# Attention inputs: fp32r halves, rests kept in PSUM, second part on ScalarE, normalisation on GpSimd, the next chunk's turn between query and key products

### What is the reference?

```python
def _layernorm(x, axis=-1, eps=1e-05):
    m = jnp.mean(x, axis=axis, keepdims=True)
    v = jnp.var(x, axis=axis, keepdims=True)
    return (x - m) / jnp.sqrt(v + eps)

def _L0_attn_ref(x, Wq, Wk, Wv, Wo):       # x (4, 1024, 256), 16 heads of 16
    q = (x @ Wq).reshape(B, T, H, Dh)
    k = (x @ Wk).reshape(B, T, H, Dh)
    v = (x @ Wv).reshape(B, T, H, Dh)
    ...                                    # causal scores, softmax, out @ Wo

x = x + 0.5 * _L0_ffn_ref(_layernorm(x), ...)
x = x + _L0_attn_ref(_layernorm(x), ...)   # its q, k, v: the stage that changes
x = x + 0.5 * _L0_ffn_ref(_layernorm(x), ...)
x = x + 0.5 * _L1_ffn_ref(_layernorm(x), ...)
x = x + _L1_attn_ref(_layernorm(x), ...)
x = x + 0.5 * _L1_ffn_ref(_layernorm(x), ...)
```

### Which lines change?

The normalised chunk and the three weights are each split into a high half, rounded to fp32r by a copy on ScalarE, and a low half, the remainder in fp32r. Each f32 product becomes three fp32r products (low weight by high input, high by high, high by low). The low half of the input is made on VectorE, that of the weights on GpSimd. The first rest of a query or key tile is written back over the product in PSUM; part 2 is copied from it by ScalarE, part 3 is the subtraction of part 2, written to bf16 directly. VectorE computes mean and variance two chunks ahead, and GpSimd applies them in two passes with broadcast operands. The turn of the next chunk comes after the two query products. The parts have a copy for even and one for odd chunks.

```diff
@@ -1145,35 +1145,42 @@
         TQ = 4
-        xnT = sb("xnT", [P, 2, KD, CH])
+        weight_hi = {n: sb(n + "_hi", list(w[n].shape), R32) for n in w}
+        weight_lo = {n: sb(n + "_lo", list(w[n].shape), R32) for n in w}
+        xnT_hi = sb("xnT_hi", [P, 2, KD, CH], R32)
+        xnT_lo = sb("xnT_lo", [P, 2, KD, CH], R32)
...
-        rest = sb("rest", [P, 2, 2, CH])
-        parts = sb("parts", [P, TQ, 3, CH], BF16)
+        parts = sb("parts", [P, 2, TQ, 3, CH], BF16)
...
@@ -1187,6 +1194,8 @@
                 for t in range(CT):
                     last = dve.bn_stats(stats[:, t, :], x[:, tiles(c, t), :].rearrange("p a d -> p (a d)"))
                 last.then_inc(s_stat, 1)
+                if not (isinstance(c, int) and c == 0):
+                    dve.wait_ge(s_xn, c)
                 dve.wait_ge(s_stat, c + 1)
...
@@ -1194,60 +1203,90 @@
                 last.then_inc(s_mv, 1)
                 dve.wait_ge(s_mv, 2 * c + 2)
                 dve.tensor_scalar(var_eps[:, :], mean_var[:, :, 1], EPS, None, ALU.add).then_inc(s_var, 1)
-                dve.wait_ge(s_rstd, c + 1)
-                if not (isinstance(c, int) and c == 0):
-                    dve.wait_ge(s_T, c * KD)
-                for t in range(CT):
-                    last = dve.tensor_scalar(xn[:, t, :], x[:, tiles(c, t), :].rearrange("p a d -> p (a d)"),
-                                             mean_var[:, t, 0:1], rstd[:, t:t + 1], ALU.subtract, ALU.mult)
-                last.then_inc(s_xn, 1)
-
-            def split(c, m):
-                base = c * TQ * 3 + 3 * m
+
+            def low_half(c, par, k):
+                dve.wait_ge(s_hi, c * KD + k + 1)
+                if not (isinstance(c, int) and c <= 1):
+                    dve.wait_ge(s_v, 2 * (c - 1))
+                dve.tensor_tensor(xnT_lo[:, par, k, :], half[:, k, :], xnT_hi[:, par, k, :], ALU.subtract).then_inc(s_lo, 1)
+
+            def rest_of(c, par, m):
                 dve.wait_ge(s_p1, c * TQ + m + 1)
-                dve.tensor_tensor(rest[:, m % 2, 0, :], qk[:, m, :], parts[:, m, 0, :], ALU.subtract).then_inc(chain, 1)
-                dve.wait_ge(chain, base + 1)
-                dve.tensor_copy(parts[:, m, 1, :], rest[:, m % 2, 0, :]).then_inc(chain, 1)
-                dve.wait_ge(chain, base + 2)
-                dve.tensor_tensor(rest[:, m % 2, 1, :], rest[:, m % 2, 0, :], parts[:, m, 1, :], ALU.subtract).then_inc(chain, 1)
-                dve.wait_ge(chain, base + 3)
-                dve.tensor_copy(parts[:, m, 2, :], rest[:, m % 2, 1, :]).then_inc(s_parts, 1)
-
-            def chunk(c, par, last=False):
-                split(c, 0)
+                dve.tensor_tensor(qk[:, m, :], qk[:, m, :], parts[:, par, m, 0, :], ALU.subtract).then_inc(s_rest, 1)
+
+            def part3(c, par, m):
+                dve.wait_ge(s_p2, c * TQ + m + 1)
+                dve.tensor_tensor(parts[:, par, m, 2, :], qk[:, m, :], parts[:, par, m, 1, :], ALU.subtract).then_inc(s_parts, 1)
+
+            def chunk(c, par, norm_ahead=True, last=False):
+                rest_of(c, par, 0)
+                rest_of(c, par, 1)
+                part3(c, par, 0)
                 if not last:
-                    norm(c + 1)
-                for m in range(1, TQ):
-                    split(c, m)
+                    for k in range(KD):
+                        low_half(c + 1, 1 - par, k)
+                part3(c, par, 1)
+                rest_of(c, par, 2)
+                if norm_ahead:
+                    norm(c + 2)
+                part3(c, par, 2)
+                rest_of(c, par, 3)
+                part3(c, par, 3)
 
             norm(0)
+            norm(1)
+            for k in range(KD):
+                low_half(0, 0, k)
             chunk(0, 0)
-            with dve.Fori(0, CHUNKS // 2 - 1) as pair:
+            with dve.Fori(0, CHUNKS // 2 - 2) as pair:
                 c = pair * 2 + 1
                 chunk(c, 1)
                 chunk(c + 1, 0)
-            chunk(CHUNKS - 1, 1, last=True)
+            chunk(CHUNKS - 3, 1)
+            chunk(CHUNKS - 2, 0, norm_ahead=False)
+            chunk(CHUNKS - 1, 1, norm_ahead=False, last=True)
 
         @block.gpsimd
         def _(pool):
             pool.memset(v_pad[:, :, :, :, :], 1.0).then_inc(s_pads, 1)
-            with pool.Fori(0, CHUNKS) as c:
+
+            def norm_apply(c):
+                wide = lambda v: v.rearrange("p (t a) -> p t a", a=1).broadcast_to([P, CT, D])
                 pool.wait_ge(s_var, c + 1)
                 pool.tensor_tensor(rstd[:, :], var_eps[:, :], const["minus_half"][:, 0:CT], ALU.pow).then_inc(s_rstd, 1)
+                if not (isinstance(c, int) and c == 0):
+                    pool.wait_ge(s_T, c * KD)
+                pool.tensor_tensor(xn[:, :, :], x[:, tiles(c, 0, CT), :], wide(mean_var[:, :, 0]), ALU.subtract).then_inc(s_centred, 1)
+                pool.wait_ge(s_rstd, c + 1)
+                pool.wait_ge(s_centred, c + 1)
+                pool.tensor_tensor(xn[:, :, :], xn[:, :, :], wide(rstd[:, :]), ALU.mult).then_inc(s_xn, 1)
+
+            norm_apply(0)
+            for n, name in enumerate(("wq", "wk", "wv")):
+                if name == "wv":
+                    norm_apply(1)
+                pool.wait_ge(s_whi, n + 1)
+                pool.tensor_tensor(weight_lo[name][:, :, :], weight[name][:, :, :], weight_hi[name][:, :, :], ALU.subtract).then_inc(s_wlo, 1)
+            with pool.Fori(2, CHUNKS) as c:
+                norm_apply(c)
 
         @block.scalar
         def _(act):
-            def keep_half(c, par, k):
+            def high_half(c, par, k):
                 act.wait_ge(s_T, c * KD + k + 1)
                 if not (isinstance(c, int) and c <= 1):
                     act.wait_ge(s_v, 2 * (c - 1))
-                act.activation(xnT[:, par, k, :], half[:, k, :], ACT.Copy).then_inc(s_Tc, 1)
-
-            def part1(c, m):
+                act.activation(xnT_hi[:, par, k, :], half[:, k, :], ACT.Copy).then_inc(s_hi, 1)
+
+            def part1(c, par, m):
                 act.wait_ge(s_qk, c * TQ + m + 1)
-                if not (isinstance(c, int) and c == 0):
-                    act.wait_ge(s_st[m], 16 * PARTS * c)
-                act.activation(parts[:, m, 0, :], qk[:, m, :], ACT.Copy).then_inc(s_p1, 1)
+                if not (isinstance(c, int) and c <= 1):
+                    act.wait_ge(s_st[par][m], 16 * PARTS * (c // 2))
+                act.activation(parts[:, par, m, 0, :], qk[:, m, :], ACT.Copy).then_inc(s_p1, 1)
+
+            def part2(c, par, m):
+                act.wait_ge(s_rest, c * TQ + m + 1)
+                act.activation(parts[:, par, m, 1, :], qk[:, m, :], ACT.Copy).then_inc(s_p2, 1)
 
             def keep_v(c, par, r):
                 act.wait_ge(s_v, 2 * c + r + 1)
@@ -1256,19 +1295,30 @@
                 act.activation(v_pad[:, par, 2 * r:2 * r + 2, :, 0:DH],
                                v_ps[:, r, :, :].rearrange("p a (h d) -> p a h d", d=DH), ACT.Copy).then_inc(s_pad, 1)
 
-            def chunk(c, par, last=False):
-                for m in range(TQ):
-                    part1(c, m)
-                keep_v(c, par, 0)
+            def chunk(c, par, first=False, last=False):
+                part1(c, par, 0)
+                part1(c, par, 1)
+                part2(c, par, 0)
                 if not last:
                     for k in range(KD):
-                        keep_half(c + 1, 1 - par, k)
+                        high_half(c + 1, 1 - par, k)
+                part2(c, par, 1)
+                part1(c, par, 2)
+                part2(c, par, 2)
+                part1(c, par, 3)
+                part2(c, par, 3)
+                if first:
+                    act.wait_ge(s_pads, 1)
+                keep_v(c, par, 0)
                 keep_v(c, par, 1)
 
-            act.wait_ge(s_pads, 1)
-            for k in range(KD):
-                keep_half(0, 0, k)
-            chunk(0, 0)
+            for name in ("wq", "wk", "wv"):
+                act.wait_ge(s_w[name], 16)
+                act.activation(weight_hi[name][:, :, :], weight[name][:, :, :], ACT.Copy).then_inc(s_whi, 1)
+                if name == "wq":
+                    for k in range(KD):
+                        high_half(0, 0, k)
+            chunk(0, 0, first=True)
             with act.Fori(0, CHUNKS // 2 - 1) as pair:
                 c = pair * 2 + 1
                 chunk(c, 1)
@@ -1280,19 +1330,23 @@
             def turn_halves(c):
                 pe.wait_ge(s_xn, c + 1)
                 if not (isinstance(c, int) and c == 0):
-                    pe.wait_ge(s_Tc, c * KD)
+                    pe.wait_ge(s_lo, c * KD)
                 for k in range(KD):
                     for t in range(CT):
                         last = pe.transpose(half[:, k, t * P:(t + 1) * P], xn[:, t, k * P:(k + 1) * P], const["ident"][:, :])
                     last.then_inc(s_T, 1)
 
-            def project(c, par, m):
-                wide = weight["wq" if m < 2 else "wk"]
```

(53 more changed lines are left out.)

### What did one profiled run look like?

The page is one execution under the profiler, slowest core; times in us unless marked ns, Lnnn a source line. Parts: engine busy times, 40 slices in busy tenths (PEclk is TensorE's granted clock), DMA queues, the critical chain, the costliest instruction groups (busy, mean ns, idle before and its releaser), DMA issues. The chain is left out here.

```text
span 3039.6 us, 45102 instructions
## 1 busy us (share of the span) xinstructions
PE 2597.0 (85%) x12888; PEld 1673.5 (55%) x12888; DVE 2076.6 (68%) x4272; ACT 1464.2 (48%) x2742; POOL 773.7 (25%) x734
## 2 busy tenths in 40 slices
PE   6999987798999898699996999986777777699997
PEld 5888854244444443488885766652223233276675
DVE  5666567766677665266664677757888898758675
ACT  3333222266666666233232566546555555356664
POOL 1001000032232332111011121105666666612120
PEclk9999988699999999699997899998888888889999
DMA  4211225322222221212110111110000000011012
GB/s 152 67 59 49 70 94 195 60 67 72 64 61 63 71 61 44 64 66 68 63 50 27 56 56 43 42 38 1 1 0 0 0 0 1 0 56 57 32 52 83
DMA packets 128306, 160.12 MB, mean 53 GB/s; under 512 B 20672, under 2 KB 83072, under 8 KB 127824
## 3 DMA queue, kind: packets, MB, share of 16 engines
q1 hardware_dynamic: 128176, 158.60, 17.6%
HBM read 131.91 MB, written 26.25 MB: 52 GB/s over the span
## 5 line engine op out<-in xcount | busy, mean ns | idle before, releaser
L1685 DVE TENSOR_REDUCE a_max_of<-a_a 128x1 f32<-128x512 f32 (+3 forms) x768 | 397.4, 553 | 173.3 <-PE a_a L1762 113.8
L1612 ACT ACTIVATE a_probs<-a_b 128x512 f32<-128x512 f32 (+3 forms) x768 | 340.4, 505 | 199.7 <-PE a_b L1774 189.7
L759 DVE SCALAR_TENSOR_TENSOR a_hid<-a_u,a_gelu_b,a_gate_bc 128x512 f32<-128x512 f32 x320 | 236.6, 745 | 181.0 <-ACT a_u L934 156.5
L2123 POOL TENSOR_TENSOR a_hc<-a_h,a_c_bc 128x512 f32<-128x512 f32 x256 | 324.7, 1272 | 102.5 <-DVE a_h L2040 100.9
L1759 PE MATMUL a_a<-a_k_stack,a_q_stack 96*128 96x512 bf16 (+3 forms) x768 | 256.9, 344 | 74.5 <-DVE a_max_of L1685 38.8
L374 ACT ACTIVATE a_silu<-a_x 128x512 f32<-128x512 f32 x160 | 95.6, 597 | 460.1 <-PE a_x L464 460.1
L934 ACT ACTIVATE a_u<-a_u,w_f_b 128x512 f32<-128x512 f32 x336 | 218.1, 656 | 189.6 <-PE a_u L1034 188.2
L2284 PE MATMUL a_y<-a_hc,w_ident 128*128 128x512 f32 x512 | 299.3, 692 | 9.9 <-POOL a_hc L2123 9.4
L233 DVE TENSOR_TENSOR a_prod<-a_silu,a_x 128x512 f32<-128x512 f32 x160 | 109.9, 687 | 235.8 <-PE a_x L470 234.2
L1774 PE MATMUL a_b<-a_q_stack,a_k_stack 99*128 99x512 bf16 (+3 forms) x768 | 244.6, 334 | 14.0 <-ACT a_probs L1612 10.8
L1566 POOL TENSOR_SCALAR_AFFINE_SELECT a_probs<-a_probs 128x512 f32<-128x512 f32 x128 | 81.2, 634 | 477.3 <-ACT a_probs L1612 477.3
(11 more groups left out here) (246 smaller groups left out, 6245.1 us busy)
## 6 DMA issues: line engine op xcount, KB each, us to landing
a_gate_bc<-gate_rows SPq DMA_DIRECT2D x288, 256.0 KB, 4.5
qk_parts<-a1i_parts SPq DMA_DIRECT2D x96, 128.0 KB
v_rows<-a1i_v_pad SPq DMA_DIRECT2D x8, 1024.0 KB, 5.8
a_v_group<-v_rows SPq DMA_DIRECT2D x16, 512.0 KB, 4.5
a_inv_wide<-den_rows SPq DMA_DIRECT2D x64, 128.0 KB, 2.7
a_q_stack<-qk_parts SPq DMA_DIRECT2D x32, 192.0 KB, 3.0
a_k_stack<-qk_parts SPq DMA_DIRECT2D x96, 64.0 KB, 3.0
a_k_stack<-qk_parts SPq DMA_DIRECT2D x32, 192.0 KB, 3.1
```

What stands on the lines that cost most here:

```text
L759: dve.scalar_tensor_tensor(out=out, in0=act_out, scalar=gelu_b1[:, u:u + 1], in1=gate_bc[:, e, :], op0=ALU.subtract, op1=ALU.mult).then_in ...
L1612: act.activation(probs[:, j % 2, h, lo:hi], b_ps[:, n % 3, lo % HALF:(hi - 1) % HALF + 1], ACT.Exp, scale=float(T) ** -0.5).then_inc(s_exp, 1)
L1685: dve.tensor_reduce(max_of[:, lo // HALF, h, i:i + 1], a_ps[:, n % 2, 0:hi - lo], AX.X, ALU.max).then_inc(s_Ac, 1)
L2123: pool.tensor_tensor(hc[:, s % 4, :], h[:, s % 4, :], c_bc[:, (s // 2) % 2, :], ALU.mult).then_inc(s_hc, 1)
```

### What were the times without the change?

| what | value |
|---|---|
| time, median of 3 runs | 3037.69 us (3035.36 to 3041.0) |
| profiled execution: its own time, and its span | 3041.31 us, 3039.6 us |
| busy over the span | TensorE 2597.0 us (85%), VectorE 2076.6 (68%), ScalarE 1464.2 (48%), GpSimd 773.7 (25%) |
| first statistics, first q/k product, last q/k store issued, first load of the attention stage issued | 399.8, 408.6, 522.7, 530.28 us |
| VectorE cast 128x512 f32 to bf16; part 1 on ScalarE from PSUM | 0.427 us; 0.597 us |
| VectorE's normalising pass of a chunk; its statistics (three steps) | 1.38 us; 1.40 + 0.38 + 0.17 us |
| turn of a chunk on TensorE, at the full clock | 1.10 us |
| costliest GpSimd pass over 128x1024 f32 elsewhere | 2.72 us |
| GpSimd power, 128x4, once a chunk | 1.006 us |
| one store's issue on SyncE, shortest and median | 0.598 and 0.618 us |
| ScalarE's wait ahead of part 1, for stores; for products | 28.8 us; 23.1 us |

### What happened to the run time?

About level: a run takes 0.31% less time than it did.

| | before | after |
|---|---|---|
| median of 20 runs each | 3037.66 us (3032.82 to 3049.15) | 3031.22 us (3022.38 to 3036.5) |
| after to before | | 0.9969, 95% interval 0.9959 to 0.9979 |
| the stage: first statistics to first load of the attention stage | 130.48 us | 121.04 us |
| of it: up to the end of the last split | 118.8 us | 100.4 us |
| of it: from there to the first load | 11.7 us | 20.6 us |

The kernel became 0.3% faster: 0.0031 of 3037.66 us is 9.4 us (6.4 to 12.5), where the medians alone differ by 6.4. In the profiled executions, one of each kernel, the stage became 9.4 us shorter; that the two figures agree to a tenth is chance. The profiled execution took 3022.72 us, 18.6 less than the one before; what goes beyond the stage lies in stages whose code did not change, and single runs after spread over 14 us.

The account below looks back on a forecast made before the run. A ring through GpSimd was to bind at 12 to 12.5 us a chunk: seven periods save 10.5 us, the opening costs 3, the tail saves 4 to 5, net 12, giving 3026 us, range 3014 to 3036.

Parts of the forecast that it names:

- VectorE bounds the stage before: Attention-input stage before: VectorE's nearly back-to-back splits set the period, busy 12.18 us in a chunk of about 14 us.
- The forecast of 9.3 us: VectorE's work left per chunk after losing eight casts and the normalising pass and gaining two low-half subtractions: about 9.3 us.
- TensorE's fp32r products: Query and key products per chunk fall from 6.9 to 5.6 us; with values and turns about 9.4 us.
- A ring through GpSimd of 12 to 12.5 us: Attention-input stage: dependency loop from turn to next turn binds at about 12 us a chunk, 12.5 with lower-clock products.
- The stores pass in 9 to 10 us a chunk: SyncE's twelve stores mostly wait for parts; at the shortest issue, about 0.6 us, a chunk passes in 9 to 10.
- The opening is 3 us later: Start of the stage: GpSimd's normalisation and weight halves come first, costing 3 us.
- The tail is 4 to 5 us shorter: End of the stage: without a store backlog it shrinks by 4 to 5 us.
- The periods were forecast to give 10.5 us: Attention-input stage: seven chunk periods save 1.5 us each, 10.5 us together.

Follow-up runs that it names:

- with 4 heads: The kernel after the change, with each query/key store issued as two of 64 partitions each: stage 182.9 us, 3085.95 us in all.

### Why was the prediction right in its sum and wrong in what ends the stage?

The forecast was 3026 us (3014 to 3036) and faster; measured were 3031.22 us by the median, and 9.4 us less by the ratio where 12 were forecast. All of it concerns one stage, from the first statistics to the first load of the attention stage, 130.5 us before and 121.0 after. The main cause is the one named first: VectorE set the period before, and its relief took the arithmetic from about 13.8 us a chunk to 11.1. What the forecast missed is that the stores of queries and keys then became the limit, at 12.4 us a chunk, because each used about 8 of the 16 DMA engines. With the same bytes stored with sixteen features instead of eight heads as the slowest dimension, the stage went from 121.0 to 112.0 us and its arithmetic did not change.

- *VectorE bounds the stage before.* Right, as far as the runs exclude the others: the kernel before, with its stores spread over sixteen features, kept the turns of its chunks 13.6 to 14.1 us apart, and the kernel after with its f32 products put back had them 11.3 us apart. VectorE's busy time fell from 12.18 us in 14 to 8.39 in 11.16. The forecast of 9.3 us does not follow from its own terms, which add up to 8.7 (12.18 - 8 x 0.43 - 1.38 + 2 x 0.68); nothing later was worked out from it.
- *TensorE's fp32r products: about 9.4 us of work a chunk.* Right in size (9.46 us), and without effect on the end: with the f32 products put back the stage took 120.6 us, against 121.0.
- *A ring through GpSimd of 12 to 12.5 us, from one turn through ScalarE's copy, VectorE's work and GpSimd's two passes to the next turn.* The ring is there; TensorE waits 1.5 to 1.7 us a chunk for GpSimd's product. But it was sized too long, and it did not end the stage. Its terms add up to 11.8 us and were rounded up to 12. The two passes took 1.90 and 1.89 us, not 1.98 and 2.24 as in another stage; from the power to the next turn 5.05 us passed instead of 5.5, from the turn to the statistics 3.9 instead of 4.1. TensorE was granted its full clock (1.00) from 416 to 499 us, where half a microsecond had been allowed for products at the lower one. The ring measured 11.0 to 11.2 us.
- *The stores pass in 9 to 10 us a chunk, since SyncE mostly waits for parts and one issue takes 0.6 us.* This is the step that failed. The shortest issue was taken for the cost of a store; twelve of them are 7.2 us, and where the rest of the 9 to 10 comes from was not worked out. In the loop unblocked issues start 0.80 us apart, two of twelve block behind the values, mostly for 1.2 to 1.9 us, and the chunk takes 12.4. Nor is it SyncE, by the traces: with its loop written out (issues 0.61 us apart) the stage was 119.5 us, with the values issued by ScalarE 124.3. With one of three parts not stored it was 108.0. An estimate from two rows gives the same pace: a store of 128 KB at 164 GB/s, as in the stretch shown below, takes 0.80 us, twelve 9.6; the 1 MB of values at 387 GB/s, as where they moved on all engines in the run with sixteen features, takes 2.7; together 12.3 us. One finding stays open: the whole runs with the loop written out came out as low as those with sixteen features (0.9941 and 0.9944 of the kernel before), which the 119.5 us of the one stage recorded do not explain.
- *The opening is 3 us later.* Right: the first product starts 11.9 us after the first statistics, 8.8 us in the kernel before.
- *The tail is 4 to 5 us shorter, without a store backlog.* Wrong in sign: from the last split to the first load 20.6 us against 11.7, since the backlog grew with faster arithmetic.

That the sum held is luck: two errors nearly cancelled. The periods were forecast to give 10.5 us and the tail 4 to 5 more. From the first product to the last split the stage lost 110.0 - 88.5 = 21.5 us; the opening gave back 3.1 and the tail 8.9, which leaves 9.5 (the stage's 9.4 but for rounding).

The trace before already had the sign. From 466 to 470 us, where no values move and only q/k stores do, its DMA share is 0.51 at 164 GB/s (the last two columns):

```profile
466.00:470.00 4.00, 4.00 (x11) 1.78 (x10) 3.48 (x7) 1.63 (x3) 0.00 (x0) 1.00 0.51 164
```

That does not mean that half of the capacity is free to them. The Trainium skill, "DMA: Bandwidth & Descriptors", section "Why a DMA increments its semaphore by 16 and not by 1", says that a transfer runs on the largest number of engines, up to 16, that divides the slowest dimension larger than one of both its sides. These runs agree: shares of 0.27 with 4 heads, 0.47 to 0.51 with 8, and 0.67 with 16 features, where they reach 1.00 in single tenths of a microsecond.

### What carries over to other kernels?

When a change speeds up what produces a stream of stores, the time that the stores need per chunk is a bound like that of any engine: measure it where they are backed up, not by the shortest issue. A DMA share that stays near 8/16 or 4/16 while one kind of transfer runs is a hint that its slowest dimension is too small; reordering that dimension is cheap when it is only a layout of weights. And a stage ends with its last landing: compare the tail after the last arithmetic as well as the period.

### What did the runs show of the hardware that was not expected?

- The same 128 KB in 1 KB rows moved at 137 to 164 GB/s in the stretches of 1 to 4 us shown with 8 heads as the slowest dimension, and at 191 GB/s, spaced by the issues, with 16 features; stores of 64 KB with 4 heads reached 96 GB/s.
- On SyncE, issues with addresses from registers followed each other 0.80 us apart (0.73 with 16 features), with fixed addresses 0.61 to 0.64 us. In the stage recorded it made 1.5 us of 121.0, while the DMA engines were the limit.
- After waits of 1.53 and 1.70 us TensorE kept the full clock in its next period (granted 1.00), after 2.62 us it got 0.66 over the 5 us that followed, a mixture of 1.2 and 2.4 GHz. So 1.1 us more on GpSimd cost 2.5 us a period.
- Subtracting in place in PSUM on VectorE took 0.70 us for 128x512 f32, 0.68 into SBUF.
